# Input rows in three groups, and another order of work in the second attention's beat

### What does this kernel compute?

```python
x = x + L0_xattn(layernorm(x), ctx)    # linear attention: softmax over the 16 channels of a head of q and of k,
                                       # out = q + (q @ (k^T v)) / (q . sum k), then @ Wp + bp
x = x + L0_ffn(layernorm(x))           # router, top 2 of 8 SwiGLU experts, one shared expert
x = x + L1_xattn(layernorm(x), ctx)    # q, k, v all with the same W and b; weights = softmax(q k^T / 16); weights @ v
x = x + L1_ffn(layernorm(x))           # router, top 1 of 8 experts with a capacity, GELU
```

### What was edited?

The input rows come in three loads instead of two: rows 0 and 1, rows 2 and 3 (on ScalarE's queue, behind the query weights), and rows 4 to 7 (on SyncE's queue, behind the third context and the fourth weights). VectorE takes the moments of rows 2 and 3 in beat 0 and norms them in beat 1; it takes the moments of rows 4 to 7 in beat 1 and norms them in beat 2. In beat_c, TensorE's order goes from (output projection, queries, transposed probabilities, transposed fourth norms, scores, probabilities times context) to (output projection, transposed probabilities, queries, probabilities times context, scores, transposed fourth norms). ScalarE's order follows it: the copies of the transposed probabilities ahead of the biased queries, then the copy of the products, the exponentials, and last the copy of the transposed fourth norms.

```diff
--- before.py
+++ after.py
@@ -108,7 +108,7 @@
 
 
 SEMS = """
-x0_in x_in consts_in consts2_in wq_in wk_in wv_in bias_in rows_in ctx_0 ctx_1 ctx_2 small_in experts_in
+x0_in x2_in x_in consts_in consts2_in wq_in wk_in wv_in bias_in rows_in ctx_0 ctx_1 ctx_2 small_in experts_in
 zeroed0 zeroed1
 moments0 rstd0 xn_ready xn_transposed xnT_ready
 kq_done kq_biased kq_max kq_centered kq_exp v_done kq_sum q_recip k_recip q_ready vr_ready
@@ -389,10 +389,10 @@
             sp.dma_start(bias4, bias_d).then_inc(s.bias_in, 16)
             load_weights(2, s.wv_in)
             load_ctx(1)
-            sp.dma_start(x_sb[:, 2 * C:], x_d[:, 2 * C:]).then_inc(s.x_in, 16)
             sp.dma_start(rows4, rows_d).then_inc(s.rows_in, 16)
             load_ctx(2)
             load_weights(3, s.rows_in)
+            sp.dma_start(x_sb[:, 4 * C:], x_d[:, 4 * C:]).then_inc(s.x_in, 16)
             sp.dma_start(routers[:, :], routers_d).then_inc(s.rows_in, 16)
             sp.dma_start(bx[:, :], bx_d).then_inc(s.rows_in, 16)
 
@@ -493,7 +493,7 @@
 
             def first_deviations(lo, hi):
 
-                after(pool, s.moments0, 2 * hi + (1 if lo == 0 else 2))
+                after(pool, s.moments0, 2 * hi + 1 + lo // 2)
                 tt(rstd0[:, lo:hi], ve0[:, lo:hi], const("minus_half", TOK).to_broadcast([TOK, hi - lo]), ALU.pow).then_inc(s.rstd0, 1)
 
             def clear(dram, rows, parts, sem):
@@ -528,7 +528,9 @@
                     after(pool, s.kq_max, a + 1)
                     tt(split(kq, 4 * HEADS), split(kq, 4 * HEADS), each(kq_m[:, :], HD), ALU.subtract).then_inc(s.kq_centered, 1)
                 if a == 0:
-                    first_deviations(2, NB)
+                    first_deviations(2, 4)
+                if a == 1:
+                    first_deviations(4, NB)
                 if c is not None:
                     inverse_deviation(1, c, s.moments1, s.rstd1)
                 if a == NB - 1:
@@ -540,7 +542,6 @@
             for t in range(NB + 3):
                 if t == 1:
                     after(pool, s.rows_in, 64)
-                    after(pool, s.x_in, 16)
                 beat_a(t)
 
 
@@ -619,6 +620,7 @@
             act.dma_start(x_sb[:, 0:2 * C], x_d[:, 0:2 * C]).then_inc(s.x0_in, 16)
             act.dma_start(consts[:, 0:CONST_EARLY], consts_d[:, 0:CONST_EARLY]).then_inc(s.consts_in, 16)
             act.dma_start(proj_w[:, 0:KC * C], proj_w_d[:, 0:KC * C]).then_inc(s.wq_in, 16)
+            act.dma_start(x_sb[:, 2 * C:4 * C], x_d[:, 2 * C:4 * C]).then_inc(s.x2_in, 16)
             act.dma_start(consts[:, CONST_EARLY:], consts_d[:, CONST_EARLY:]).then_inc(s.consts2_in, 16)
 
 
@@ -732,6 +734,12 @@
                     copy(xn3T[a % 2], bank(4, KC * TOK)).then_inc(s.xn3T_ready, 1)
                 if t + 1 < NB:
                     context_rows(t + 1)
+                if b is not None:
+                    after(act, s.p_transposed, b + 1)
+                    after(act, s.pc_done, b)
+                    full = (KCH - 1) * TOK
+                    copy(pT[:, 0:full], bank(1, full, KR))
+                    copy(pT[0:KLAST, full:], bank(1, TOK, KLAST, at=full)).then_inc(s.pT_ready, 1)
                 if a is not None:
                     after(act, s.qk_done, a + 1)
                     after(act, s.score_done, a - 1)
@@ -739,24 +747,18 @@
                         nc.scalar.activation(qkT[a % 2][:, g * TOK:(g + 1) * TOK], bank(5, TOK, at=g * TOK), ACT.Identity,
                                              bias=bw[:, g:g + 1]).then_inc(s.qkT_ready, 1)
                 if b is not None:
-                    after(act, s.p_transposed, b + 1)
-                    after(act, s.pc_done, b)
-                    full = (KCH - 1) * TOK
-                    copy(pT[:, 0:full], bank(1, full, KR))
-                    copy(pT[0:KLAST, full:], bank(1, TOK, KLAST, at=full)).then_inc(s.pT_ready, 1)
-                if e is not None:
-                    after(act, s.xn4_transposed, e + 1)
-                    copy(split(rowsT[:, :], KC)[:, :, e * TOK:(e + 1) * TOK], split(bank(0, KC * TOK), KC)).then_inc(s.xn4T_ready, 1)
+                    after(act, s.pc_done, b + 1)
+                    after(act, s.out1_done, b)
+                    copy(pcT, bank(7, KC * TOK)).then_inc(s.pcT_ready, 1)
                 if a is not None:
                     after(act, s.neg_max, a + 1)
                     after(act, s.p_recip, a - 1)
                     after(act, s.p_transposed, a - 1)
                     nc.scalar.activation(p_sb[a % 2][:, 0:KEYS], bank(6, KEYS, TOK), ACT.Exp, bias=p_neg[:, :], scale=1.0 / math.sqrt(C),
                                          accum_out=p_sum[a % 2][:, :]).then_inc(s.p_ready, 1)
-                if b is not None:
-                    after(act, s.pc_done, b + 1)
-                    after(act, s.out1_done, b)
-                    copy(pcT, bank(7, KC * TOK)).then_inc(s.pcT_ready, 1)
+                if e is not None:
+                    after(act, s.xn4_transposed, e + 1)
+                    copy(split(rowsT[:, :], KC)[:, :, e * TOK:(e + 1) * TOK], split(bank(0, KC * TOK), KC)).then_inc(s.xn4T_ready, 1)
 
             context_rows(0)
             products_of_weights()
@@ -803,7 +805,7 @@
                 return nc.vector.tensor_scalar(out, src, mv[kind][:, 0:1], rstd[kind][:, :], ALU.subtract, ALU.mult)
 
             def first_moments(lo, hi):
-                done = 0 if lo == 0 else 2 * lo + 1
+                done = 2 * lo + lo // 2 if lo < 4 else 10
                 for n in range(lo, hi):
                     nc.vector.bn_stats(bn0[:, 6 * n:6 * (n + 1)], row(x_sb, n)).then_inc(s.moments0, 1)
                 dve.wait_ge(s.moments0, done + hi - lo)
@@ -813,7 +815,7 @@
                 nc.vector.tensor_scalar(ve0[:, lo:hi], split(mv0[:, :], NB)[:, lo:hi, 1], EPS, None, ALU.add).then_inc(s.moments0, 1)
 
             def first_norms(lo, hi):
-                dve.wait_ge(s.rstd0, 1 if lo == 0 else 2)
+                dve.wait_ge(s.rstd0, 1 + lo // 2)
                 for n in range(lo, hi):
                     nc.vector.tensor_scalar(row(rows_sb, n), row(x_sb, n), mv0[:, 2 * n:2 * n + 1], rstd0[:, n:n + 1],
                                             ALU.subtract, ALU.mult).then_inc(s.xn_ready, 1)
@@ -866,10 +868,14 @@
                     dve.wait_ge(s.kq_biased, a + 1)
                     reduce(kq_m[:, :], split(kq, 4 * HEADS), ALU.max).then_inc(s.kq_max, 1)
                 if a == 0:
+                    after(dve, s.x2_in, 16)
+                    first_moments(2, 4)
+                if a == 1:
+                    first_norms(2, 4)
                     after(dve, s.x_in, 16)
-                    first_moments(2, NB)
-                if a == 1:
-                    first_norms(2, NB)
+                    first_moments(4, NB)
+                if a == 2:
+                    first_norms(4, NB)
                 if b is not None:
                     after(dve, s.kv_done, b + 1)
                     tt(kvm, bank(6, KC * KV), const("headmask"), ALU.mult).then_inc(s.kvm_ready, 1)
@@ -1354,6 +1360,13 @@
                     for k in range(KC):
                         last = mm(bank(7, C, TOK, at=C), pcT[:, k * TOK:(k + 1) * TOK], wx[:, k * C:(k + 1) * C], start=k == 0, stop=k == KC - 1)
                     last.then_inc(s.out1_done, 1)
+                if b is not None:
+                    after(pe, s.p_ready, b + 1)
+                    after(pe, s.pT_ready, b)
+                    for c3 in range(KCH):
+                        rows = KR if c3 < KCH - 1 else KLAST
+                        last = tr(bank(1, TOK, rows, at=c3 * TOK), p_sb[b % 2][:, c3 * KR:c3 * KR + rows], ident[0:TOK, 0:TOK])
+                    last.then_inc(s.p_transposed, 1)
                 if a is not None:
                     after(pe, s.xn3T_ready, a + 1)
                     after(pe, s.qkT_ready, KC * a)
@@ -1365,24 +1378,6 @@
                                       start=k == 0, stop=k == KC - 1)
                     last.then_inc(s.qk_done, 1)
                 if b is not None:
-                    after(pe, s.p_ready, b + 1)
-                    after(pe, s.pT_ready, b)
-                    for c3 in range(KCH):
-                        rows = KR if c3 < KCH - 1 else KLAST
-                        last = tr(bank(1, TOK, rows, at=c3 * TOK), p_sb[b % 2][:, c3 * KR:c3 * KR + rows], ident[0:TOK, 0:TOK])
-                    last.then_inc(s.p_transposed, 1)
-                if e is not None:
-                    after(pe, s.xn4_made, e + 1)
-                    after(pe, s.xn4T_ready, e)
-                    transpose_rows(0, xn4(e)).then_inc(s.xn4_transposed, 1)
-                if a is not None:
-                    after(pe, s.qkT_ready, KC * (a + 1))
-                    after(pe, s.p_ready, a)
-                    for k in range(KC):
-                        last = mm(bank(6, KEYS, TOK), qkT[a % 2][:, k * TOK:(k + 1) * TOK], cT[a][:, k * KEYS:(k + 1) * KEYS],
```

(14 more changed lines are left out.)

### Where does the old version spend its time?

How to read it: one execution, slowest core, us unless ns; L and a number is a source line. 1 busy time by engine, 2 the same in 40 slices (tenths; PEclk the granted TensorE clock), 3 DMA queues, 4 the chain that set the end, 5 groups by cost and what they waited for, 6 DMA issues and landing times.

```text
span 479.1 us, 7580 instructions
## 1 busy us (share of the span) xinstructions
PE 400.1 (84%) x2440; PEld 319.0 (67%) x2441; DVE 211.8 (44%) x577; ACT 136.8 (29%) x344; POOL 120.6 (25%) x144
## 2 busy tenths in 40 slices
PE   8699999669807999999999998599995009999991
PEld 7588888555603667767767764468884009999991
DVE  2786888535503545445445441346654200122121
ACT  1112222212002243443343342254442003432420
POOL 0345556630660010000000000566510420112122
PEclk9999999757966999999999999869999557999997
DMA  8997750409222038010010000332992250786100
GB/s 263 362 400 267 280 228 1 155 23 369 85 77 87 22 73 190 27 39 22 22 44 22 22 22 13 110 103 87 330 409 100 60 155 1 280 313 239 40 8 21
DMA packets 20622, 64.31 MB, mean 134 GB/s; under 512 B 4105, under 2 KB 11324, under 8 KB 17524
## 3 DMA queue, kind: packets, MB, share of 16 engines
q1 hardware_dynamic: 13926, 50.76, 29.3%
q0 software_dynamic: 4768, 10.27, 7.9%
q10 hardware_dynamic: 1902, 2.94, 1.8%
HBM read 52.42 MB, written 11.99 MB: 134 GB/s over the span
## 4 chain that ended last, share of the span: by engine, by line
PE 73%; POOL 6%; DVE 6%; DMA 5%; issue 4%; ACT 2%; SPq 1%; POOLq 0%; DVEq 0%; ACTq 0%
PE psum L1267 14%; PE psum L1430 8%; PE psum L1441 7%; PE psum L1269 5%; PE psum L1280 5%; PE psum L1279 4%; PE psum L1134 4%; POOL rows_by_slot L552 3%; PE psum L1122 3%; PE psum L1176 3%; PE psum L1156 3%; PE psum L1382 3%; DMA x_sb<-in_x 3%; PE psum L1392 2%; PE psum L1199 2%
## 5 line engine op out<-in xcount | busy, mean ns | idle before, releaser
L1267 PE MATMUL psum<-wres,xgT 128*64 x192 | 88.0, 609 | 1.8 <-DVE xgT L979 1.4
L1269 PE MATMUL psum<-wt,xgT 128*64 128x512 f32 x192 | 87.6, 607 | 0.0
L566 POOL DMA_INDIRECT wres<-results_by_slot,slots x16 | 16.4, 1026 | 129.6 <-DMA results_by_slot<-y_sb 125.7
L1267 PEld LDWEIGHTS psum<-wres,xgT 128*64 128x64 f32 x192 | 25.5, 139 | 34.3 <-issue 33.1
L1279 PE MATMUL psum<-wres,hT 128*64 x192 | 44.1, 379 | 2.3 <-ACT hT L613 2.3
L1280 PE MATMUL psum<-wt,hT 128*64 128x256 f32 x192 | 44.1, 379 | 0.0
L785 DVE TENSOR_TENSOR h_sb<-h_sb,psum 128x256 f32<-128x256 f32 x48 | 20.2, 421 | 52.8 <-ACT h_sb L696 52.8
L1430 PE MATMUL psum<-wres 128*128 128x150 f32 x256 | 37.1, 306 | 0.7 <-DVE wres L1079 0.7
L1430 PEld LDWEIGHTS psum<-wres 128*128 128x128 f32 x256 | 36.0, 203 | 1.1 <-issue 0.9
L775 ACT ACTIVATE wres<-psum,b 128x150 f32<-128x150 f32 x64 | 24.6, 386 | 42.5 <-PE psum L1430 36.1
L984 DVE COPY wt<-wres 128x512 f32 x96 | 36.1, 420 | 0.7 <-issue 0.7
(11 more groups left out here) (180 smaller groups left out, 683.8 us busy)
## 6 DMA issues: line engine op xcount, KB each, us to landing
wres<-in_experts SPq DMA_DIRECT2D x8, 2304.0 KB, 9.1
wres<-in_w SPq DMA_DIRECT2D x16, 1024.0 KB, 8.0
wres<-in_ctx SPq DMA_DIRECT2D x10, 361.0 KB, 3.7
rows_by_slot<-consts POOLq DMA_DIRECT2D x1, 2409.4 KB, 16.4
wres<-rows_by_slot SPq DMA_DIRECT2D x8, 301.2 KB, 3.8
rows_by_slot<-consts POOLq DMA_DIRECT2D x1, 2048.0 KB, 8.7
xg<-rows_by_slot SPq DMA_DIRECT2D x16, 128.0 KB, 2.0
results_by_slot<-y_sb SPq DMA_DIRECT2D x16, 128.0 KB, 1.7
```

What stands on the lines that cost most here:

```text
L1267: mm(bank(j, rows=ROWS0), xgT[:, k * P:k * P + ROWS0], gu_part(off, k, j), start=k == 0, stop=k == KC - 1)
L1269: last = mm(bank(j)[ROWS0:P], xgT[:, k * P + ROWS0:(k + 1) * P], wt[j * KC + k][:, :], start=k == 0, stop=k == KC - 1)
```

### How long did it take before?

| | us |
|---|---|
| median of 3 runs | 478.32 (475.92 to 478.44) |
| profiled execution | 480.9, span 479.1 |
| TensorE busy | 400.1 (84%) |
| VectorE busy | 211.8 (44%) |
| ScalarE busy | 136.8 (29%) |
| GpSimd busy | 120.6 (25%) |
| mean granted TensorE clock | 0.904 of full speed |

### What was predicted before the run?

VectorE was taken as the bound at the start and TensorE in a steady beat of layer 1. The terms -2.0 - 0.8 + 6.5 + 0.7 = +4.4 on 478.3 gave 482.7 us, range 479.5 to 486.

### Faster or slower?

Slower: a run takes 1.9% more time than it did.

The changed kernel takes 486.93 us (median; 485.61 to 489.23) against 477.25 us (475.92 to 478.44) for the kernel before in the same comparison: 1.0187 times as long, 95% interval 1.014 to 1.0234. The change makes the kernel slower by about 1.9%. The forecast was 482.7 us with a range of 479.5 to 486, and the measured time lies above that range.

What follows compares the result with a forecast made beforehand.

Steps and rivals of the forecast that it cites:

- The copy behind the exponentials: Second attention, beats 4 to 8: router logits wait for ScalarE's late copy of transposed norms, net +1.3 us a beat, +6.5.
- The last beats' order: Last beats of the second attention: the logits also wait behind the copy of the final products, +0.7 us.
- Beats 1 to 3: Second attention: probabilities times context covers TensorE's wait for the biased queries, -0.8 us over these beats.
- The start: First beats: rows 2 and 3 load early, the exponentials' sum starts 2.0 us sooner, VectorE's gaps take the rest: -2.0 us.

Runs made afterwards that it cites:

- input half alone: The kernel before with the loads, moments and norms in three groups, nothing of the second attention changed: 478.20 us, ratio 0.9976 (0.9947 to 1.0005).

### Why the prediction missed the time

The kernel became slower for the reason that was forecast, but by 9.7 us (median to median) and not by 4.4. Two steps failed above all: the lower clock behind the last stall was left out of the sum (2.5 to 3.8 us), and the 2.0 us from the early input rows did not last. A third, smaller one is the 0.8 us that beats 1 to 3 were to bring and did not keep. The figures by stretch are of single profiled executions (the one of the kernel after took 489.23 us, 2.3 more than the median), so they need not add up to the 9.7 us. Point by point:

**The copy behind the exponentials: right, and the main cause.** The forecast was that TensorE's router logits would stall about 1.45 us a beat, because ScalarE now copies the transposed fourth norms only after the exponentials of the same beat. Measured: 1.46 us in each of four beats and 1.63 us in the fifth; a beat went from 6.38 to 7.66 us, net 1.28 where 1.3 was said. Over the five beats that is 6.2 us, where 6.5 was said (1.28 in each of three, 1.17 and 1.15 in the other two, from output projection to output projection). With the copy put back ahead of the exponentials, and all else as changed, the wait was 0.34 us and the kernel took 480.63 us, 1.0059 times the kernel before, instead of 486.93 and 1.0187.

**The clock behind the last stall: missing from the sum.** The forecast took the tail, from the last stall to the second router, at the full speed that it had in the kernel before. But TensorE was busy for only 0.42 us of the 2 us around the last stall, its granted clock was 0.67 over the next 2 us, and 0.50 from then on. The last twelve products took 2.88 us where they had taken 1.58. From the output projection of that beat to the second router it took 13.72 us, and 9.01 before. With the copy early in all beats this took 9.96 us, with the same work in the same order: 3.8 us less. With the copy early in that one beat alone it took 10.95 us, 2.8 us less, though four stalls of 1.46 us stood before it. With the copy late in that beat alone, the products were again 2.88 us long and the stretch took 12.81, and with all copies late but the input untouched it took 12.45: 2.9 and 2.5 us more than with the copy early in all beats. The clock falls in every one of these tails, and the late stall only brings it forward: in the kernel before it falls behind the last logits (0.55 over 370 to 372 us), with the copy early in all beats shortly ahead of them (0.92 over 366 to 368), and in the kernel after already ahead of the last products. So the price varies with the moment of the fall. The Trainium skill ("TensorE: Matmul & The Clock Gate", "What's actually happening") has just two levels for this clock, 1.2 and 2.4 GHz, chosen by how busy the array has been; the profile agrees, with 0.50 and 1.00 on either side of the fall.

**The last beats' order: right within 0.3 us.** The copy of the final products was said to hold up the logits, +0.7 us. With all copies early, so that the clock stays up until shortly before the last logits, the stretch from the output projection of the fifth beat with a stall to the second router takes 9.96 us instead of 9.01, 0.95 more; some 0.3 us of that is the last logits at half clock (0.81 us instead of 0.49).

**Beats 1 to 3: gained as forecast, then lost again.** Moving the products over the wait for the biased queries was to bring 0.8 us. From the first transposes to the output projection of beat 3 it took 19.71 us instead of 20.47, 0.76 us less. But to the output projection of beat 4 it then took 8.44 us instead of 6.38, 0.78 more than the net 1.28 of a stall. The old wait is gone, and a new one is there, for VectorE's residual of the batch before, which the products need before they may overwrite its bank. TensorE of the kernel after:

```profile
323.28 1.55 PE L1387 MATMUL psum<-wres 121*128 121x100 f32 x12 [0.19 <-DVE wres L1040]
...
329.51 1.55 PE L1387 MATMUL psum<-wres 121*128 121x100 f32 x12 [0.51 <-DVE wres L1040]
```

The forecast had not followed what else the products wait for when they start sooner in the beat.

**The start: wrong.** The sum over the exponentials was to start 2.0 us sooner, and all of that was to last. It did start 1.64 us sooner (2.09 with the input half alone), and TensorE gave it back by its fourth batch, which it reached 0.75 us later than before. The failed step is the sentence that VectorE's gaps would take the moved moments and norms: they were put ahead of the masked products, and TensorE waited 2.25 and 0.39 us for these. Here, too, the clock is a large part. The kernel before had half clock behind its wait of 4.29 us, which cost it 1.7 us in two groups (1.78 and 2.62 us, against 1.12 and 1.56 after); that fall is gone, but a new one came behind the wait of 2.25 us. When the wait of 2.25 us ended TensorE was still 1.00 us ahead of the kernel before; then its clock fell to 0.50, the next twelve projections took 3.84 us instead of 2.75, and the matmuls behind those started 0.55 us later than before (31.67 against 31.12). With the moved moments and norms put behind the masked products the first of these waits was 0.33 us and the second was gone (0.48 and 0.97 us came in elsewhere), the clock stayed at 1.00, and TensorE reached its fourth batch at 46.31 us, against 47.98 before. The input half alone measured 0.9976 times the kernel before (0.9947 to 1.0005), which by itself allows both nothing and the forecast 2.0 us; with the two pieces moved it measured 0.9940 (0.990 to 0.9981) and was 2.0 us faster than the half as written. So the early load has a gain, and the place of the two pieces on VectorE took it, through the waits and the clock together; no run separates the two.

The account of the second attention, where the forecast had -0.8 + 6.5 + 0.7 = 6.4 and the trace +10.89: 3.8 us for the clock where nothing was counted, 0.8 us that beats 1 to 3 did not keep, 0.3 us more for the tail's order and 0.3 us less for the stalls. The new order of the beat alone, with the input untouched, took 487.92 us, ratio 1.0202 (1.0154 to 1.0249): the whole loss is there.

What stays open is why the profiled run after reached the second attention 2.18 us sooner (307.02 against 309.20). The kernel with the input untouched got there as early (306.96 us), so the change does not explain it. Nor does the granted clock between 92 and 104 us, which differs from run to run: a run with the same 0.50 there as before started at 307.47.

### What carries over to other kernels?

When work moves within an engine's in-order stream, list for every piece that moved who waits for it and when, not only who is now served sooner: a copy of 0.32 us behind the exponentials cost about 6 us. A new wait of TensorE has two prices, its length and the matmuls after it if the clock falls; the second was 2.5 to 3.8 us for the last wait of 1.6 us, and more than 1 us for a wait of 2.25 us at the start. An early load pays only if the work that it frees stands behind what the bounding engine waits for: the same loads gave nothing that the runs could show in one order and 0.6% in another. And when two orders of a loop are compared by stretches, take marks at which both have done the same work.

### What did the runs show of the hardware?

Norms of input rows take 0.40 us each on VectorE, but one that starts while GpSimd subtracts the maxima takes 2.00 us (VectorE in the kernel after; GpSimd is at it from 22.49 to 24.50):

```profile
22.65 2.00 DVE L820 TENSOR_SCALAR rows_sb<-x_sb,mv,rstd 100x256 f32<-100x256 f32 x1
```

Before, six norms in one group met that subtraction once and took 3.61 us; in two groups they met it twice and took 2.32 + 2.96 = 5.28 us. So the split itself cost VectorE about 1.7 us. The Trainium skill ("SBUF — State Buffer", "SBUF: two separate sides") says that a VectorE instruction in a mode that uses two ports shares a pair of ports with GpSimd, and that whichever starts first holds the pair for the whole instruction. The trace agrees: the norm that started at 22.33, ahead of GpSimd, took 0.40 us, and the one behind it ended only at 24.65.

One late wait was enough to bring the fall of the clock forward: four waits of 1.46 us, each with busy beats between, left it at 1.00, and so did one of 1.85 us between two such beats; one of 1.63 us, with the tail and its few matmuls behind it, was followed by 0.50 within 4 us in each of the three runs that had it. The length of a wait alone does not say it: in the first beats of the kernel after, one of 2.05 us left the clock at 1.00 and the next, of 2.25 us, was followed by 0.50.
